# Redrawing the tables that share row pieces and squares between VectorE, ScalarE and GpSimd

### What does this kernel compute?

```python
xn = _layernorm(x, axis=-1)
# attention
s = jnp.einsum('bhtd,bhsd->bhts', q, k)
s = s - s.mean(axis=-1, keepdims=True)
mad = jnp.abs(s).mean(axis=-1, keepdims=True) + 1e-06     # over the whole row
s = s / mad * score_gain
s = jnp.where(causal[None, None], s, jnp.asarray(-1000.0, s.dtype))
r = jnp.maximum(s, 0.0) ** POWER                          # POWER = 4
att = r / (r.sum(axis=-1, keepdims=True) + 1e-06)
y = jnp.einsum('bhts,bhsd->bhtd', att, v)
...
# experts: the two best of eight for each row
z = x1 * x2
s = jax.nn.silu(jnp.einsum('bsf,fg->bsg', z, wg) + bg)
...
x = x + attention(xn) + experts(xn)
```

### What does the change do?

The three tables of pieces, the three tables of squares, `ROOM` and one number of `WITHOUT` are drawn anew. ScalarE takes 11 pieces a quad where it took 9 in the twelve middle quads, 7 where it took 5 in the first three, and 13 where it took 10 in the last. The pieces that it holds in a middle quad were 8 of one part and 1 of two; they are 6 of one part and 5 of two. GpSimd squares 16 halves in a middle quad as before, with one of them moved from the second step (384 columns) to the third (256 columns).

```diff
-    PLAN = ["AV", "AV", "VVAV", "AVVA", "V", "AV", "VV", "V", "V", "AV", "VVVA", "AVV"]
-    PLAN_EARLY = ["VV", "VV", "VAVV", "VVVA", "V", "VA", "VV", "V", "V", "VV", "VVVA", "VVA"]
-    PLAN_LATE = ["AV", "AV", "VVVA", "AVVA", "V", "VA", "AV", "V", "V", "VV", "VAVA", "VVA"]
+    PLAN = ["AV", "AV", "VVAV", "AAVV", "V", "AV", "VA", "V", "V", "AV", "AAVV", "VVA"]
+    PLAN_EARLY = ["V", "VA", "AAVVV", "VVVA", "V", "VA", "VV", "V", "V", "VV", "AVV", "AVVV"]
+    PLAN_LATE = ["AV", "AV", "VAVA", "AVVA", "V", "AV", "AV", "A", "V", "VA", "VAVA", "VVA"]
...
-    POOL_SQUARES = [(0, 1), (0,), (0,), (0, 1), (0, 1), (1,), (1,), (0,), (0,), (0,), (0,), (0, 1)]
-    POOL_EARLY = [(), (), (), (), (1,), (1,), (), (), (), (), (), ()]
-    POOL_LATE = [(0,), (0,), (1,), (0, 1), (0, 1), (0,), (1,), (), (0,), (0,), (1,), (1,)]
+    POOL_SQUARES = [(0, 1), (), (0, 1), (0, 1), (0, 1), (1,), (1,), (0,), (0,), (0,), (0,), (0, 1)]
+    POOL_EARLY = [(), (), (), (), (1,), (), (1,), (), (), (), (), ()]
+    POOL_LATE = [(0,), (0,), (), (0, 1), (0, 1), (0,), (1,), (0,), (0,), (0,), (1,), ()]
...
-    WITHOUT = [38, 39, 43, 47, 51, 59, 67, 71, 74, 75, 81, 83, 91, 95, 103, 106, 107, 110, 111, 117, 119, 127, 130, 131, 134, 135, 139, 143, 155, 167, 175]
+    WITHOUT = [38, 39, 43, 47, 51, 59, 67, 71, 74, 75, 81, 83, 91, 95, 103, 106, 107, 110, 111, 117, 119, 127, 130, 131, 134, 135, 139, 143, 155, 167, 174]
...
-    ROOM = [0, 0, 2, 1, 1, 0, 2, 0, 2, 1, 0, 1]
+    ROOM = [1, 0, 1, 1, 1, 0, 3, 0, 1, 2, 0, 1]
```

### What did one profiled run look like?

How to read it: one execution, slowest core, us unless ns; L and a number is a source line. 1 busy time by engine, 2 the same in 40 slices (tenths; PEclk the granted TensorE clock), 3 DMA queues, 4 the chain that set the end, 5 groups by cost and what they waited for, 6 DMA issues and landing times.

```text
span 771.7 us, 23559 instructions
## 1 busy us (share of the span) xinstructions
PE 708.1 (92%) x8661; PEld 310.8 (40%) x8661; DVE 672.6 (87%) x1962; ACT 632.4 (82%) x1374; POOL 586.0 (76%) x594
## 2 busy tenths in 40 slices
PE   7988888788999999999999989999999999998885
PEld 6632221223444344444445334443434444442225
DVE  7668998989889898999888998889989898899982
ACT  3777998989888887888888978889888888788970
POOL 4004887876989889697878988788978979789880
PEclk8996998999999999999999999999999999999998
DMA  9876123166335433232534434052254623321388
GB/s 259 286 214 231 39 61 72 51 168 176 75 85 176 131 107 87 83 130 54 157 103 121 139 97 128 22 159 102 48 120 134 162 82 111 110 58 28 82 110 172
DMA packets 58371, 91.22 MB, mean 118 GB/s; under 512 B 8960, under 2 KB 41344, under 8 KB 58256
## 3 DMA queue, kind: packets, MB, share of 16 engines
q1 hardware_dynamic: 43200, 75.21, 34.6%
q0 software_dynamic: 10784, 12.53, 7.2%
q10 hardware_dynamic: 4272, 1.98, 0.9%
HBM read 61.29 MB, written 28.06 MB: 116 GB/s over the span
## 4 chain that ended last, share of the span: by engine, by line
PE 49%; POOL 17%; ACT 13%; DVE 12%; issue 7%; DMA 2%; DVEq 0%; ACTq 0%; SPq 0%; POOLq 0%
PE bank L996 19%; PE bank L1007 13%; POOL W L693 8%; DVE W L1349 8%; ACT U L848 6%; PE bank L1079 5%; PE bank L1088 4%; POOL W L682 3%; POOL sorted_x L632 3%; PE bank L920 3%; ACT W L869 2%; DVE junk_V L1341 2%; POOL weighted_y L657 2%; ACT junk_A L840 2%; PE bank L1034 1%
## 5 line engine op out<-in xcount | busy, mean ns | idle before, releaser
L1349 DVE SCALAR_TENSOR_TENSOR W<-bank,U 128x512 f32<-128x512 f32 (+1 forms) x512 | 300.7, 650 | 22.8 <-ACT U L848 20.4
L693 POOL TENSOR_TENSOR W<-W 128x1024 f32<-128x1024 f32 (+3 forms) x216 | 303.8, 1420 | 18.2 <-DVE W L1349 7.8
L996 PE MATMUL bank<-W,VS 128*10 128x512 f32 (+3 forms) x1536 | 292.6, 500 | 20.6 <-POOL W L693 9.9
L996 PE MATMUL bank<-U,usel 128*10 128x512 f32 (+3 forms) x1536 | 287.9, 499 | 0.0
L848 ACT ACTIVATE U<-bank 128x512 f32<-128x512 f32 (+1 forms) x512 | 251.6, 594 | 26.4 <-PE bank L1088 26.3
L1341 DVE TENSOR_SCALAR_CACHE_REDUCE junk_V<-bank 128x128 bf16<-128x128 f32 (+3 forms) x493 | 220.5, 493 | 36.6 <-PE bank L1079 34.2
L869 ACT ACTIVATE W<-W 128x1024 f32<-128x1024 f32 (+3 forms) x168 | 148.9, 911 | 9.3 <-POOL W L682 8.1
L1088 PE MATMUL bank<-QS,KS 48*128 48x512 bf16 (+3 forms) x768 | 134.5, 330 | 10.7 <-DVE W L1349 8.8
L682 POOL TENSOR_SCALAR_AFFINE_SELECT W<-W 128x512 f32<-128x512 f32 x127 | 81.6, 643 | 68.4 <-DVE W L1349 41.7
L840 ACT ACTIVATE junk_A<-bank 128x512 bf16<-128x512 f32 (+2 forms) x147 | 82.4, 564 | 43.5 <-PE bank L1079 40.8
L996 PEld LDWEIGHTS bank<-U,usel 128*10 128x10 f32 x1536 | 67.2, 92 | 84.4 <-issue 78.0
(11 more groups left out here) (166 smaller groups left out, 648.2 us busy)
## 6 DMA issues: line engine op xcount, KB each, us to landing
wb<-in_experts SPq DMA_DIRECT2D x39, 707.0 KB, 5.7
qk_parts<-parts SPq DMA_DIRECT2D x8, 768.0 KB, 6.0
KS<-qk_parts SPq DMA_DIRECT2D x192, 32.0 KB
QS<-qk_parts SPq DMA_DIRECT2D x192, 32.0 KB
xt_all<-sorted_x SPq DMA_DIRECT2D x39, 130.0 KB, 5.9
sorted_x<-xt_all SPq DMA_DIRECT2D x3, 1300.0 KB, 12.5
xn_row<-weighted_y POOLq DMA_DIRECT2D x6, 512.0 KB, 6.5
v_stationary<-vb SPq DMA_DIRECT2D x4, 640.0 KB, 4.9
```

The costliest lines, as they stand in the source:

```text
L693: pool.tensor_tensor(some, some, some, ALU.mult).then_inc(r_ready[n % NU], 1)
L996: last = pe.matmul(acc[32 * g:32 * g + VW, lo:HALF], usel[:, :] if of_u else VS[q % 2][:, j, :, g], (U if of_u else W)[n % NU][:, g, 0:HAL ...
L1349: vec.scalar_tensor_tensor(W[n % NU][:, g, 0:w], score(n, k), 0.0, U[n % NU][:, g, 0:w], ALU.max, ALU.mult).then_inc(w_done, 1)
```

### How long did it take before?

| | |
|---|---|
| median of 3 runs | 774.3 us |
| profiled execution, its own time | 773.55 us |
| span of its trace | 771.7 us |
| TensorE matmul busy | 708.1 us, 92% |
| VectorE busy | 672.6 us, 87% |
| ScalarE busy | 632.4 us, 82% |
| GpSimd busy | 586.0 us, 76% |
| chain that ended last | TensorE 49%, GpSimd 17%, ScalarE 13%, VectorE 12%, issue 7% |

### What did the forecast say?

The prediction took TensorE to bound the middle quads, with VectorE and ScalarE level in the early ones. Nearly nothing in the middle, about -1 us early and no term for squares and stores were summed as about -1.5 us: 772.5 us, within 765 to 781.

### What happened to the run time?

The edit saved 0.63% of the run time.

The changed kernel takes 768.89 us (median of 6 runs, 766.01 to 769.41) against 773.36 us before (median of 6 runs, the three of above and three beside the changed kernel, 771.69 to 775.49). The medians differ by 4.5 us; the ratio of the runs is 0.9937 with a 95% interval of 0.992 to 0.9953, that is about 4.9 us or 0.6%. The profiled execution took 769.41 us and its trace spans 767.7 us, 4.0 us less than the trace of before.

The account below looks back on a forecast made before the run.

Parts of the forecast that it names:

- no clear change as the likeliest case: Whole kernel: a time within 0.5% of the kernel before, chance 0.43, against 0.31 for faster and 0.26 for slower.
- a term that the forecast put at nothing: Whole kernel: the shifted squares and stores, said to change no amount of work worth a term.
- The shifted squares and stores change no amount of work worth a term: Whole kernel: moving squares and stores was given no term of its own in the sum.
- TensorE sets the pace in the middle: Middle quads: TensorE busy 43.31 of 45 us, ScalarE about 40.5 and VectorE about 39 after, so nearly nothing gained or lost.
- ScalarE takes 3.1 us more in a middle quad and VectorE sheds at least 1.9: Middle quads: ScalarE gets four more two-part pieces and two fewer one-part, 3.1 us; VectorE sheds at least 1.9 us.
- The early quads move the end by about -1 us: Three early quads, VectorE and ScalarE level at 44.9 us: end moves between -5 and +7 us, put near -1.
- The strongest way to the other side: Two-part pieces ahead of U make ScalarE late: 788 us at most, more likely 779; slower has chance 0.26.

### Why was the prediction right in its range and wrong in its likeliest case?

The forecast was 772.5 us, between 765 and 781, with no clear change as the likeliest case (0.43). The kernel takes 768.89 us, 0.6% faster (0.5 to 0.8%), to which the forecast gave 0.31. That the time lies in the range is partly luck: most of the gain comes from a term that the forecast put at nothing. Its sum also has a slip: of its -1.5 us only -1 is named, and 774.3 - 1.5 is 772.8, not 772.5.

The main cause of the gain, of some 3 of the 4.9 us, is that GpSimd comes in time with its masks, squares and sums in the middle quads; it is not the row sums that move from VectorE to ScalarE. With the new piece tables alone, which take 22 us of work off VectorE (650.8 us busy in place of 672.6), the kernel kept its time: 1.0021, interval 0.9996 to 1.0045. With the new places of squares, row stores and experts' stages alone it took 769.6 us, 0.9948. In ten middle quads, from the 5th to the 14th and at full clock in every trace, the kernel before needs 445.84 us, the changed one 443.05, the one with the new pieces alone 446.01, the one with the row stores alone 442.98 and the one with the moved square alone 443.21. So two separate edits of GpSimd's list, each without any new row piece, show that its order sets this time. That its lateness is the link is read from the traces: its squares hold 10.2% of the middle's chain of waits before and 6.5% with the stores alone, and ScalarE's waits for its masks fall from 5.0 to 2.1 us, while TensorE's weight loads wait 6.8 us for its squares in place of 7.6. No run measured the link by itself. The other some 2 us are made by the new tables of the first three quads and the last: with these alone the kernel took 771.36 us, 0.9974. One part of it lies behind the last accumulator copy, 16.55 us in place of 18.24, and goes with the new squares of the last quad; the rest is open.

- "The shifted squares and stores change no amount of work worth a term": this step failed. The amount is as small as it said (the moved square saves GpSimd 1.467 - 1.040 = 0.43 us a quad, the stores nothing), but the place is worth 2.6 to 2.9 us in ten quads. A row store of 1 us that stands ahead of a mask or of squares in GpSimd's list delays ScalarE or TensorE where GpSimd has no slack; with the stores in other steps the ten quads took 442.98 us in place of 445.84. The two edits remove the same delay: the changed kernel with the old row stores still ran at 0.9945.
- TensorE sets the pace in the middle, with 43.31 of 45 us busy, so nothing is to be gained there: this was half right. No relief of VectorE helped. But a busy share of 96% was read as a bound, and it is none: the same 6120 matmuls between the same two copies keep TensorE busy for 431.62 us before and for 429.85 us with the stores alone. The Trainium skill, in Perfetto Trace Analysis, section Identifying the Most-Contended Engine, says that TensorE's matmul busy share is not a good measure of how near the engine is to its limit. The trace agrees by these 1.77 us that vanish without a matmul less.
- ScalarE takes 3.1 us more in a middle quad and VectorE sheds at least 1.9: the direction was right, the sizes too large. In ten quads ScalarE's busy time rises by 18.7 us (395.25 against 376.59), 1.9 a quad, and VectorE's falls by 13.5 us, 1.35 a quad. With the new pieces alone ScalarE's rise is 16.1 us, 1.6 a quad, half of the forecast; most of the rest is the moved square, which makes one of its own squares wider. The forecast added the rows of a sum and of its accumulator's readout, and these overlap. ScalarE's instructions of the changed kernel in order of time, where a piece of one part stands between others:

```profile
61.72 0.63 ACT L840 ACTIVATE junk_A<-bank 128x512 bf16<-128x512 f32 x1
62.19 0.23 ACT L840 ACTIVATION_READ_ACCUMULATOR junk_A<-bank 128x1 f32 x1
62.28 1.67 ACT L848 ACTIVATE U<-bank 128x384 f32<-128x384 f32 x4
```

The sum starts at 61.72, its readout at 62.19, before the sum's record ends, and the next instruction at 62.28: the piece holds the engine for 0.56 us, not for 0.60 + 0.20. A group's mean times its count is work as recorded, and only starts of neighbours tell what an instruction costs its engine.
- The early quads move the end by about -1 us: this size is neither shown nor refuted. With the early piece table alone the kernel ran at 1.0015 (0.9998 to 1.0033); with the early and late tables of pieces and squares together at 0.9974, about 2 us, but neither the early pieces nor the squares of the ends (0.9999) bring them alone. Which of these tables does it is open.
- The strongest way to the other side, that ScalarE comes late with U behind two pieces of two parts, did not come about in the measured time. With the pieces alone the interval does not leave 1 behind, and in the changed kernel ScalarE's own waits for pieces fell from 32.4 to 21.9 us: it used slack that it had.

### What carries over to other kernels?

When several engines are all near 85 to 95%, the engine with the least busy time can still hold the chain, because it does its short jobs in program order: look at its share of the chain of waits, and at what small job stands ahead of the one that is waited for, before moving work between the fullest engines. Test the parts of a combined change one by one and also take each one out of the whole: here two edits each removed the same 2.6 to 2.9 us, so what one adds says little of what its removal costs. Time the same work between two fixed points, in a stretch with a steady clock; there the traces of these kernels fall into two groups, 445.84 to 446.01 us and 442.61 to 443.68, while the whole times of one kernel spread over 3.4 us (766.01 to 769.41).

### What did the runs show of the hardware that was not expected?

The preparation ahead of the first quad, the same code in all kernels, ends at different times: its last cast starts between 56.53 and 58.91 us in the eleven traces. TensorE's granted clock falls in this stretch in some executions and not in others. The same four matmuls in order of time, before:

```profile
52.02 3.66 PE L920 MATMUL bank<-xnT_all,wa 128*128 128x512 f32 x4 [1.94 <-ACT parts L738]
```

And in the changed kernel:

```profile
51.43 1.98 PE L920 MATMUL bank<-xnT_all,wa 128*128 128x512 f32 x4 [1.94 <-ACT parts L738]
```

They take 3.66 us, mostly at the half level (1.2 GHz; the mean granted clock of this stretch is 0.53), and 1.98 us at the full one (2.4 GHz; 1.00), after the same idle time of 1.94 us, which is 1.7 us of the 2.1. The busy time by stretch of the preparation, up to the last cast, before and after, where the mean granted clock is 0.91 and 1.00:

```profile
0.00:58.62 58.62, 48.73 (x235) 31.68 (x235) 39.99 (x181) 36.36 (x56) 11.49 (x29) 0.91 0.84 252
```

```profile
0.00:56.54 56.54, 45.28 (x235) 30.51 (x235) 40.02 (x181) 36.16 (x56) 10.31 (x28) 1.00 0.85 258
```

So 2.1 us of the 4.0 between the two traces is not the change's. The Trainium skill, in TensorE: Matmul & The Clock Gate, section What's actually happening, says that the throttled state is the default and that activity lifts it. The trace agrees in so far as the mean granted clock of the kernel before is 1.00 in the ten quads, with TensorE busy for 431.62 of 445.84 us, and 0.90 between the last cast and the 8th copy, with TensorE busy for 151.55 of 175.68. The six executions of the changed kernel differ the same way: the shortest, of 764.3 us, has the highest mean granted clock, 0.970, and the longest, of 767.7 us, has 0.962.
